# Two gated attention layers with routed experts on one core: the last MLP's order, its six buffers, tables ahead of the barrier, and parity counts and four token buffers in the expert tiles

## What was changed

In the last MLP, `BUFFERS` is 6; DVE's body takes norm_stats(t+2) directly after gain(t+1), ahead of normed(t-1); GpSimd's body does after(t) ahead of scatter(t-3), except in the last step, where the scatter stays ahead, and tag follows. The part Sort is gone: its instructions are DVE's last ones of the MLP (`vector_tables`), and one drain and barrier is gone with it. (The MLPs "c" and "e" keep their order.)

In the tiles, loads count in two semaphores, by the pair's parity, and `load(t)` no longer waits for earlier loads; both row numbers are read ahead of its other two waits. `token` has four buffers, and prepare(t) waits for the scatter of t-4 in place of t-2.

```diff
-BUFFERS = 4
+BUFFERS = 6
...
         if t.reg is not None or t.n + 1 < MSTEPS:
             gain(t + 1)
-        if m.after == "route" and t.n > 0:
+        if t.n + 2 < MSTEPS:
+            norm_stats(t + 2)
+        if t.n > 0:
             normed(t + -1)
...
         if m.after == "route" and t.n > 2:
             place(t + -3)
-        if t.n + 2 < MSTEPS:
-            norm_stats(t + 2)
-        if m.after == "norm" and t.n > 0:
-            normed(t + -1)
         finish(t)
...
         bases(last)
         place(last)
+        vector_tables(dve, m)
...
-        if m.after == "route" and t.n > 2:
+        if m.after == "route" and t.n == MSTEPS - 1:
             scatter(t + -3)
         after(t)
+        if m.after == "route" and 2 < t.n < MSTEPS - 1:
+            scatter(t + -3)
         if m.after == "route":
             tag(t)
...
         for n in range(BUFFERS):
-            pool.wait_ge(m.scattered[n], 16 * MB * (MSTEPS // BUFFERS))
+            pool.wait_ge(m.scattered[n], 16 * MB * len(range(n, MSTEPS, BUFFERS)))
...
+def tiles_in(s, t):
+
+    return s["odd_tiles_in" if t.parity else "even_tiles_in"]
...
     def load(t):
-        if (due := s["x_in"].due(t, lambda x: 32 * x)) is not None:
-            sp.wait_ge(s["x_in"].sem, due)
-            apart(sp, k, t)
+        at = []
+        for n in range(2):
+            tile = 2 * t.n + n if t.reg is None else sp.snap(t.reg * 4 + (2 * t.n + n))
+            at.append(sp.value_load(k.tile_row[0:1, bass.ds(tile, 1)], min_val=0, max_val=ROWS - P))
         if (due := s["t_full"].due(t, lambda x: x - 1)) is not None:
...
         for n in range(2):
-            tile = 2 * t.n + n if t.reg is None else sp.snap(t.reg * 4 + (2 * t.n + n))
-            row = sp.value_load(k.tile_row[0:1, bass.ds(tile, 1)], min_val=0, max_val=ROWS - P)
-            sp.dma_start(k.tx[:, t.parity, n], m.src[bass.ds(row, P), :]).then_inc(s["x_in"].sem, 16)
+            sp.dma_start(k.tx[:, t.parity, n], m.src[bass.ds(at[n], P), :]).then_inc(tiles_in(s, t).sem, 16)
...
-        pool.wait_ge(s["x_in"].sem, s["x_in"].at(t, lambda x: 32 * (x + 1)))
+        pool.wait_ge(tiles_in(s, t).sem, tiles_in(s, t).at(t, lambda x: 32 * (x // 2 + 1)))
...
-        if (due := rows_out.due(t, lambda x: 32 * (x // 2))) is not None:
+        if (due := rows_out.due(t, lambda x: 32 * (x // 2 - 1))) is not None:
             pool.wait_ge(rows_out.sem, due)
...
-        pool.tensor_copy(k.token[:, t.parity].unsqueeze(2), k.tx[:, t.parity, :, TOKEN:TOKEN + 1]).then_inc(s["biased"].sem, 1)
+        pool.tensor_copy(k.token[:, t.n % 4].unsqueeze(2), k.tx[:, t.parity, :, TOKEN:TOKEN + 1]).then_inc(s["biased"].sem, 1)
...
-            pool.indirect_dma_start(m.dst.rearrange("b s c -> (b s) c"), bass.IndirectOffsetOnAxis(ap=k.token[:, t.parity, n:n + 1], axis=0),
+            pool.indirect_dma_start(m.dst.rearrange("b s c -> (b s) c"), bass.IndirectOffsetOnAxis(ap=k.token[:, t.n % 4, n:n + 1], axis=0),
...
-            Sort(k),
```

More of the change, by code:

```diff
@@ L1277, in __init__ @@
                         based=1, placed=3, tagged=1)
-            self.numbered, self.counted = k.sem("numbered"), k.sem("counted")
+            self.numbered, self.counted, self.listed = k.sem("numbered"), k.sem("counted"), k.sem("listed")
             self.scattered = [k.sem(f"scattered{n}") for n in range(BUFFERS)]
@@ L1761, in gpsimd_mlp, with vector_tables @@
         for n in range(BUFFERS):
-            pool.wait_ge(m.scattered[n], 16 * MB * (MSTEPS // BUFFERS))
+            pool.wait_ge(m.scattered[n], 16 * MB * len(range(n, MSTEPS, BUFFERS)))
     if m.after == "norm":
         gains(Step(MSTEPS - 1))
[L1769 to L1776, removed]
+def vector_tables(dve, m):
     k, E = m.k, EXPERTS
@@ L1809, in __init__ @@
         self.k, self.src, self.dst, self.w = k, src, dst, w
-        self.s = k.signals(dict(x_in=32, even_rows_out=16, odd_rows_out=16, biased=1, t_full=1, xt=1, w1_in=2, h_full=2, relu_scalar=2, relu_vector=2, y_full=1, out=1), PAIRS)
+        self.s = k.signals(dict(even_tiles_in=16, odd_tiles_in=16, even_rows_out=16, odd_rows_out=16, biased=1, t_full=1, xt=1, w1_in=2, h_full=2, relu_scalar=2, relu_vector=2, y_full=1, out=1), PAIRS)
+def tiles_in(s, t):
+    return s["odd_tiles_in" if t.parity else "even_tiles_in"]
 def sync_tiles(sp, m):
@@ L1891, in turn @@
     def turn(t):
-        pe.wait_ge(s["x_in"].sem, s["x_in"].at(t, lambda x: 32 * (x + 1)))
+        pe.wait_ge(tiles_in(s, t).sem, tiles_in(s, t).at(t, lambda x: 32 * (x // 2 + 1)))
         if (due := s["xt"].due(t, lambda x: x)) is not None:
@@ L2045, in __init__ @@
         self.chosen = self.sb("chosen", [P, 2, (MB + 1) * EXPERTS], BF16)
-        self.tile_row, self.token = self.sb("tile_row", [P, TILES], I32), self.sb("token", [P, 2, 2], I32)
+        self.tile_row, self.token = self.sb("tile_row", [P, TILES], I32), self.sb("token", [P, 4, 2], I32)
         self.tile_numbers = self.sb("tile_numbers", [P, TILES])
@@ L2576, in _ @@
                 sp.dma_start(dst, src).then_inc(r.loaded_first, 16)
-            sync_phases(sp, {SelfAttention: sync_self, CrossAttention: sync_cross, Mlp: sync_mlp, Sort: nothing, Tiles: sync_tiles, Prepare: nothing},
+            sync_phases(sp, {SelfAttention: sync_self, CrossAttention: sync_cross, Mlp: sync_mlp, Tiles: sync_tiles, Prepare: nothing},
                         {SelfAttention: sync_attention_ahead, CrossAttention: sync_attention_ahead, Mlp: sync_mlp_ahead})
@@ L2585, in _ @@
             gpsimd_later_constants(pool, k, made)
-            phases(pool, {SelfAttention: gpsimd_self, CrossAttention: gpsimd_cross, Mlp: gpsimd_mlp, Sort: nothing, Tiles: gpsimd_tiles, Prepare: nothing},
+            phases(pool, {SelfAttention: gpsimd_self, CrossAttention: gpsimd_cross, Mlp: gpsimd_mlp, Tiles: gpsimd_tiles, Prepare: nothing},
                    {SelfAttention: lambda eng, part: gpsimd_ahead(eng, part, attention_rstd),
@@ L2595, in _ @@
             act.activation(w.gates[:, :], w.raw_gates[:, :], ACT.Tanh).then_inc(r.gated, 1)
-            phases(act, {SelfAttention: scalar_self, CrossAttention: scalar_cross, Mlp: scalar_mlp, Sort: nothing, Tiles: scalar_tiles, Prepare: scalar_prepare})
+            phases(act, {SelfAttention: scalar_self, CrossAttention: scalar_cross, Mlp: scalar_mlp, Tiles: scalar_tiles, Prepare: scalar_prepare})
         @block.tensor
@@ L2602, in _ @@
             tensor_first(pe, k, w, r)
-            phases(pe, {SelfAttention: tensor_self, CrossAttention: tensor_cross, Mlp: tensor_mlp, Sort: nothing, Tiles: tensor_tiles, Prepare: tensor_prepare})
+            phases(pe, {SelfAttention: tensor_self, CrossAttention: tensor_cross, Mlp: tensor_mlp, Tiles: tensor_tiles, Prepare: tensor_prepare})
         @block.vector
@@ L2611, in _ @@
             vector_first(dve, k, w, r)
-            phases(dve, {SelfAttention: vector_self, CrossAttention: vector_cross, Mlp: vector_mlp, Sort: vector_sort, Tiles: vector_tiles, Prepare: vector_prepare},
+            phases(dve, {SelfAttention: vector_self, CrossAttention: vector_cross, Mlp: vector_mlp, Tiles: vector_tiles, Prepare: vector_prepare},
                    {SelfAttention: lambda eng, part: vector_ahead(eng, part, attention_norm),
```

## The computation

```
x = x + tanh(g_xattn[1]) * L1_xattn(layernorm(x), ctx, ...)
x = x + tanh(g_ffn[1])   * L1_ffn(layernorm(x), ...)

def L1_ffn(x, gate_w, gate_b, w1, b1, w2, b2):       # E = 8 experts, hidden 512
    xf = x.reshape(-1, 128)
    top1 = argmax(xf @ gate_w.T + gate_b, axis=-1)
    for e in range(E):
        h = relu(xf @ w1[e].T + b1[e])
        y_e = h @ w2[e].T + b2[e]
        out = where(top1 == e, y_e, out)
    return out
```

## The kernel as it stood

| | us |
|---|---|
| median of 3 runs | 1604.08 |
| lowest and highest of them | 1591.75, 1609.3 |
| the profiled execution's own time | 1605.65 |
| its span, first to last instruction | 1603.9 |
| PE, DVE, ACT, POOL busy | 1343.1, 925.9, 705.4, 767.5 |
| mean granted clock of PE, share of full | 0.918 |

### Its profile

The page is one execution under the profiler, slowest core; times in us unless marked ns, Lnnn a source line. Parts: engine busy times, 40 slices in busy tenths (PEclk is TensorE's granted clock), DMA queues, the critical chain, the costliest instruction groups (busy, mean ns, idle before and its releaser), DMA issues. The chain is left out here.

```text
span 1603.9 us, 56436 instructions
## 1 busy us (share of the span) xinstructions
PE 1343.1 (84%) x22833; PEld 861.1 (54%) x22834; DVE 925.9 (58%) x2397; ACT 705.4 (44%) x1485; POOL 767.5 (48%) x1355
## 2 busy tenths in 40 slices
PE   3899999999967959999999995969999969645666
PEld 2455555555535725555555553645556536535666
DVE  3566767676634646766777764454677666443222
ACT  1455555555534416555566562422444424203332
POOL 3233333232322836877777875782232225652344
PEclk8899999999997979999999997995999989867887
DMA  3340000000000362334244231220111113211111
GB/s 79 98 104 20 17 20 17 22 16 17 9 12 27 98 180 72 95 99 129 83 111 129 85 100 31 74 72 20 30 34 34 29 45 93 86 67 49 53 54 32
DMA packets 145313, 97.92 MB, mean 61 GB/s; under 512 B 20533, under 2 KB 141964, under 8 KB 145068
## 3 DMA queue, kind: packets, MB, share of 16 engines
q1 hardware_dynamic: 142252, 88.06, 20.0%
q0 software_dynamic: 2816, 6.37, 1.1%
HBM read 40.31 MB, written 54.61 MB: 59 GB/s over the span
## 5 line engine op out<-in xcount | busy, mean ns | idle before, releaser
L611 ACT ACTIVATE space<-scores 128x512 f32<-128x512 f32 x576 | 314.0, 551 | 333.6 <-PE scores L470 220.5
L697 DVE TENSOR_REDUCE space<-scores 128x2 f32<-128x512 f32 (+1 forms) x512 | 306.7, 623 | 213.0 <-PE scores L470 147.2
L441 PE MATMUL scores<-space 32*128 32x256 f32 (+1 forms) x2304 | 194.0, 405 | 22.1 <-DVE space L697 15.7
L839 POOL TENSOR_SCALAR_AFFINE_SELECT space<-space 128x512 f32<-128x512 f32 x128 | 81.3, 635 | 273.4 <-ACT space L611 273.4
L470 PE MATMUL scores<-space 32*128 32x256 f32 (+1 forms) x2048 | 151.4, 358 | 0.4 <-issue 0.4
L851 POOL TENSOR_TENSOR space<-space 128x1024 f32<-128x1024 f32 x64 | 151.3, 2365 | 0.0
L441 PEld LDWEIGHTS scores<-space 32*128 32x128 f32 x2304 | 94.9, 189 | 87.9 <-DVE space L697 76.6
L843 POOL TENSOR_SCALAR_AFFINE_SELECT space<-space 128x512 f32<-128x512 f32 x128 | 88.4, 691 | 72.8 <-ACT space L611 72.7
L470 PEld LDWEIGHTS scores<-space 32*128 32x128 f32 x2048 | 84.7, 188 | 18.1 <-issue 1.2
L1948 ACT COPY space<-w_w 128x516 f32 x40 | 24.9, 622 | 124.5 <-DVE space L1983 75.2
L466 PE MATMUL scores<-space,selectors 32*128 32x256 bf16 (+1 forms) x1024 | 73.0, 256 | 6.5 <-issue 5.0
(11 more groups left out here) (324 smaller groups left out, 2948.0 us busy)
## 6 DMA issues: line engine op xcount, KB each, us to landing
by_expert<-blank SPq DMA_DIRECT2D x33, 1040.0 KB, 9.4
space<-by_expert SPq DMA_DIRECT2D x40, 130.0 KB
space<-in_x SPq DMA_DIRECT2D x32, 128.0 KB, 2.2
space<-xx SPq DMA_DIRECT2D x32, 128.0 KB, 2.3
xo<-space SPq DMA_DIRECT2D x32, 128.0 KB, 2.0
space<-xo SPq DMA_DIRECT2D x16, 256.0 KB
space<-xm SPq DMA_DIRECT2D x32, 128.0 KB, 2.2
w_w<-in_L_ffn_w SPq DMA_DIRECT2D x8, 256.0 KB
```

What stands on the lines that cost most here:

```text
L441: last = pe.matmul(a.score_bank(j)[:, 0:n], q[rows, e * P:(e + 1) * P], keys[rows, 0:n], start=not cut, stop=True, skip_group_check=True)
L611: act.activation(pt[:, 2 * pair:2 * pair + 2, lo:S], a.score_banks(pair)[:, :, S + lo:2 * S], ACT.Exp, bias=0.0, scale=1.0)\
L697: last = dve.tensor_reduce(out[:, c % 2, 2 * pair:2 * pair + 2], banks[:, :, 0:n], AX.X, ALU.max, negate=True)
L839: pool.affine_select(out=block, in_=block, compare_op=ALU.is_ge, fill=0.0, base=0, pattern=[[0, 4], [1, P]], channel_multiplier=-1).then_i ...
```

## Measured

Faster: a run takes 3.4% less time than it did.

The changed kernel took 1545.76 us (median of four runs, 1542.42 to 1551.26); four runs of the kernel before had a median of 1603.98. The ratio is 0.966, 95% interval 0.961 to 0.970: faster by 3.4%. The forecast was 1547. That the medians agree to 1 us is in part luck: between the two profiled executions 54.4 was gained where 57 was forecast, and the profiled execution of the changed kernel lies 5.5 above its median, that of the kernel before 1.7 above its own.

The account below looks back on a forecast made before the run. Bounds: the tiles' load and scatter circle, the last MLP's GpSimd and DVE circle, and serial tables. Gains 13.0 + 4.0 + 40 = 57 off 1605.65 give 1548.7, or 1547 us for the median; range 1531 to 1566.

Parts of the forecast that it names:

- the circle of the tiles: Tiles: finish, scatter, landing, prepare, load and PE's turn form a circle of 14.73 us per two pairs, shortened to 9.9.
- the circle of GpSimd and DVE: Last MLP: two in-order queues wait for each other; GpSimd's period was to fall from 15.0 to 11.2 us.
- the serial tables: After the last MLP: DVE's tables run behind a barrier; moving them beside scatter issue was to gain 4.0 us.
- Last MLP: Both new orders and six buffers in the last MLP were to gain 13.0 us, ends 8 to 15.
- the walk: Last MLP, body by body: body 4 starts at 1370, first of the twelve closing scatters at 1412.7, 14.4 us earlier.
- five exclusions: Last MLP: by the skill page, normed and scatter issue exclude each other in five bodies of 1.11, giving back 5.6 us.
- Tiles: Expert tiles: eight shorter circles gain 38.6 us, the tail 2.0, the start nothing; rounded down to 40.
- Cold PE: Rival in the tiles: PE stays at half clock, circle 12.0, time 1563 us; chance 0.17.
- Loads not binding: Rival in the tiles: turns are never late, PE's own 7.6 to 7.9 per two pairs binds, 1530 us; chance 0.10.
- No gain in the MLP: Rival in the last MLP: the edit brings no gain and loses 1.4, time 1561 us; chance 0.08.
- a hidden link: Rival in the tiles: an unseen link (DVE, ScalarE or SP) keeps the circle at 14, about 1582 us; chance 0.06.
- the collision of loads with scatters: Rival in the tiles: loads beside scatter issue land later; 7.1 us more eats all gain, 10 gives 1627; chance 0.03.

Follow-up runs that it names:

- the six traces of the changed MLP: Traces of the changed kernel and variants keeping its full MLP edit; from GpSimd's first rstd to the first of the twelve closing scatters 84.13 to 84.94 us.
- the experiment on the last step: Changed kernel with GpSimd's power ahead of the scatter in the MLP's last step too; ratio 0.971 to the kernel before.
- the experiments that lengthen the idle to 2.4 to 3.7: Changed kernel with two token buffers, or with the loads as before; ratios 0.983 and 0.982 to the kernel before.
- prepare ahead: Changed kernel with prepare one pair further ahead, prepare(t+2) before scatter(t); 1529.73 us, ratio 0.957 to the kernel before.

## Looking back

### Why the prediction was right

*What bounds the kernel.* Right in all three places: the circle of the tiles (cut at two links, 4.6 shorter), the circle of GpSimd and DVE, and the serial tables.

*Last MLP: 13.0 forecast, 12.0 measured (11.8 through the twelve scatters).* What was mis-sized is the price of DVE's new order. The prediction put 1.4 on collisions of normed with scatters; there at most 0.2 was added for each. The collisions were with the bias: 0.93 for each of two L1616, 0.80 for a cast, 0.46 for a gate's product, 3.1 in all by the rows above. And DVE's statistics waited for their load in body 2 as well (1.54 at 1348.08), where the prediction counted such a wait in body 1 only. Both fall in the two bodies ahead of the third period, where the walk lost its time: rstd of body 4 came at 1372.48 instead of 1370, and from there on the periods of 10.95 and 11.23 are the 11.2 that it took. The first of the twelve scatters came 2.4 later than the walk's 1412.7. GpSimd's order alone, without these collisions and this wait, has rstd of body 4 at 39.64 after the first rstd, where the six traces of the changed MLP have 41.24 to 41.63. Here that would be 1370.5. So the walk's 1370 holds without DVE's half, and most of the 2.4, 1.6 to 2.0, is what that half cost. How this divides between the wait and the collisions is not settled. The credit was misplaced as well: the prediction gave the gain to both orders together, but a circle of two queues opens where it is cut once, and GpSimd's cut is enough.

*The rule weighed there.* Normed and a scatter's issue did not exclude each other (1.08 and 0.96, side by side). By the Trainium skill (SBUF — State Buffer, Who interferes with whom) five exclusions would have given back 5.6; whether normed ran in the two-port mode that this rule needs, the trace doesn't show. The same section of the Trainium skill says that a VectorE instruction with two inputs in SBUF contends with a GpSimd instruction that reads SBUF. That part the traces bear out: the gate's product became 1.21 instead of 0.75 beside the bias here, and 2.55 in the experiment on the last step.

*The added wait.* DVE's statistics did wait for the load in a steady body (2.34 at 1379.96), though the prediction had the load there in time. That one cost nothing: GpSimd was issuing scatters, and its next period was 10.95. In body 2 there are no scatters to cover such a wait, and GpSimd's power waited for DVE there (1.95) and in body 3 (3.05 at 1365.75).

*Six buffers.* Needed, as assumed: with four, finish waited 2.6 to 4.0.

*Tables: 4.0 forecast, 4.1 measured.* They ran inside the scatters, which kept their durations (14.16 in all, before 14.00).

*Tiles: 40 forecast, 38.5 measured.* The links came out as written: prepare at 3.59 (forecast 3.6 to 4.6), the second load on its way at 5.33 (5.4), its landing 1.88 (2.15), PE's turn at 7.39 (7.6), the next finish at 9.93 (9.85). The mean circle was 10.15: the first two took 10.4 each, with a group of eight matmuls at the half clock (1.91) after 2.02 of idle, and the other six 10.05. The tail gained 1.45 instead of 2.0, and the start 0.4. The count by parity has no share in it, as the prediction said (the wait for earlier loads wasn't late).

*The rivals.* Cold PE did not come true, but was near: PE's clock fell in the first circle here, and the experiments that lengthen the idle to 2.4 to 3.7 show it fall in part of theirs. Loads not binding (1530) is not what this change does; prepare ahead nearly does it: 0.957 of 1604 is 1535. No gain in the MLP and a hidden link are excluded by the stages. For the collision of loads with scatters, the landing was 1.88, shorter than before. A kernel that makes scatters and loads collide on purpose was not tried.

### What to carry to other kernels

Where two in-order queues wait for one another in a circle, look for the one link whose cut opens it, and make the second cut only if a run shows that it brings more: here GpSimd's order gave the whole MLP gain, and DVE's brought waits and collisions that cost 1.3 to 2.5. Follow the chain link by link from the trace, with each issue, register read and landing in it; the sum of links forecast the steady circle to 2% (9.85 against 9.93 in the circle shown and 10.05 on average), and the largest link left in it (two scatter issues ahead of prepare) was worth the next 14 us (tiles 104.71 to 90.42).

### What was unexpected of the hardware

- Some of DVE's small operations stretch to the end of GpSimd's: 128x32 in 1.12 instead of 0.19 beside a 128x512 sum of 1.27. The one that began at 1351.43 ended with the bias of 1351.24. For it, its like at 1360.28 and the cast at 1361.76 the collision cost about what was left of the bias, however short they are themselves. The gate's product at 1353.19, with 0.67 of the bias left, lost 0.46, and the reduction at 1361.54 nothing.
- GpSimd's issue of an indirect DMA is not held by DVE's normed (0.96) and hardly by the operations of the tables (0.96, once 1.11). Beside the gate's product it sometimes is: 1.52 where it began with 0.55 of that product still to run, against 1.05 (in the body before that 1.73, with 0.60 to run). Where it began 0.09 into the product it took 1.05, with 0.72 to run.
- PE's clock after idle is not a matter of that idle time alone: after 3.18 and 3.02 the eight matmuls took 1.07 (granted 1.00), after 2.75 and 2.57 they took 1.75 and 1.55 (granted 0.64).
